# Filler products on TensorE in the last token steps and the plan, and a new order of GpSimd's residual sum and list scatters

## The chip, the cores and the metric

One of the eight cores of a Trainium2 chip runs the whole kernel. The metric is the device time of one execution in microseconds; less is better. TensorE has a granted clock with two levels, 1.2 and 2.4 GHz; the profile gives it as a share of the full one (0.50 and 1.00).

## The reference

The kernel computes one pre-norm decoder layer over `x` of 64 sequences, 64 positions and 256 features, which is 4096 tokens. It has three parts, each added to a residual:

1. `x = x + attn(layernorm(x))`: linear attention with 16 heads of 16 features. q and k are products of two small projections, scores are `q k^T` under a causal mask without softmax, the head outputs are normalised and projected by `wo`.
2. `x = x + xattn(layernorm(x), ctx)`: for each token a 16 by 16 softmax over its own heads (`einsum('bshd,bsgd->bshg')`), then the values and a projection.
3. `x = x + ffn(layernorm(x))`, which is `h = rmsnorm(.)`, `out = residual + routed + shared`:

```python
topk_w, topk_ids = jax.lax.top_k(softmax(h @ gate_w.T), 4)     # weights normalised to sum 1
buf[expert, pos] = h[token]                                    # 32 experts, up to 1024 rows each
act = silu(g) * u                                              # g, u = split(buf @ w13)
routed[token] += (act @ w2) * weight
shared = silu(h @ shared_gate_w) * (h @ shared_up_w) @ shared_down_w
```

All of it is float32.

## The kernel before, in words

The tokens are 32 tiles of 128 (`NT = 32`). Everything up to the routing is one software pipeline, written out flat: `pipeline(eng, step)` calls `step` for n = 0 to 36 on every engine, and in step n a part of the work with lag `A0, A1, A2, T1, T2, C = 0..5` handles tile n - lag. `st.on(lag)` says whether that tile exists. So in steps 33 to 36 the pipeline drains: the work of lag `A2` ends with step 33, that of `T1` with step 34, that of `T2` with step 35, and step 36 has only `C` left. `C` is the last part of a tile: the second residual, two normalisations, the shared expert, the gate, and for each token the slots in the experts' row lists.

The five engines run their own instruction lists in order and meet by semaphores. In `C` of one tile the order is:

- VectorE adds the projection `Wo_ps` to the residual (L943), takes its statistics, makes `y` (L959) and `hrow` (L972).
- TensorE transposes `hrow` into the bank `TB` (L504), ScalarE copies it to `hT`. TensorE makes the shared expert's two products (L574) and the gate's logits (L509 to `TB`).
- ScalarE makes the sigmoid; VectorE takes the best four experts, makes `act_s` (L1038), and `topf`, `oh`, `mask_h` (L1040, L1042, L1048). TensorE multiplies `act_s` by `w_sd` (L636) and counts positions (L641, L642).
- VectorE waits for these and for GpSimd's `res_ok`, makes `pk` (L1062), adds to the residual (L1064), and by a chain of short operations makes `slot` (L1101).
- GpSimd waits for `slot_ok` and scatters the tile's rows to the experts' buffers in device memory, four indirect DMAs (L1268), and the token numbers to the lists, four more (L1275).

GpSimd's `step` has, in this order: the sum `resid + y` of lag `C` (L1283), which gives `res_ok`; the sum of the bias `resid + b_x` of lag `A2` (L1286); the wait for `slot_ok`; four row scatters; four list scatters. So the sum of step n + 1 stands behind the list scatters of step n.

TensorE's `step` has between its groups the weighted values of lag `T2` (`weighted`, L529, in two halves), the scores of lag `T1` (`scores`, L518), and the projection of `att` by `W_o` (L509 to `S`), which VectorE's L943 of the next step reads. `TA` is the bank for the projections `v_ps` and `kv_ps`; the latter is last read by VectorE's L1054 in step 33 (`kv_cp`).

After the pipeline comes the plan: TensorE counts rows by expert (L663), VectorE derives blocks (L1110 to L1117), TensorE (L665 to L668), VectorE (L1119 to L1127), TensorE (L673, L675), and VectorE writes `eid`, the expert of each of the 160 row blocks (L1130). SyncE waits for `eid_ok` and for `h_sent`, which counts the landed row scatters of all tiles, and then loads blocks of rows to `xg` (L440). TensorE waits for `eid_ok` and the experts' weights and runs `step2` over the 160 blocks (L504, L708, L719): transposes, two projections, silu, one projection. GpSimd scatters the results (L1314). Last, VectorE weighs and sums four results per token (L1205 on), and SyncE writes them out.

Of the kernel before, what the change touches and what calls it, by code (L numbers as in the profile page):

```python
# [30 lines left out]
D = 256  # L31
# [4 lines left out]
TOPK = 4  # L36
# [9 lines left out]
def decoder_layer_kernel(nc, a, out):  # L46
    NB, _, _ = a["x"].shape
    T = NB * L
    NT = T // P
# [21 lines left out]
    with ExitStack() as ctx:  # L71
# [410 lines left out]
        def _(pe):  # L482
# [24 lines left out]
            def project(bank, lhs, w, done, biased=False):  # L507
                for k in range(KC):
                    last = mm(bank, lhs[:, k, :], w[:, k], start=(k == 0 and not biased), stop=(k == KC - 1))  # L509
                last.then_inc(s[done], 1)  # L510

            def scores(st, first, last):

                if st.on(T1):
                    for c in range(first, last):
                        for j in range(4):
                            r = slice(PADW * j, PADW * (j + 1))
                            done = mm(KK[r, c * PADW:(c + 1) * PADW], q_t[r, c].rearrange("p h t -> p (h t)"),  # L518
                                      k_t[r, c].rearrange("p h t -> p (h t)"), start=True, stop=True)
                    if last == NP:  # L520
                        done.then_inc(s["sc_ps"], 1)
# [21 lines left out]
            def step(st):  # L543
                if st.on(A1):
                    st.wait("xT_ok", A1)
                    st.wait("x1T_ok", A2 + 1)
                    features(st, QQ, 0, "q_ps")
                    st.wait("kp_ok", A1 + 1)
                    st.wait("scm_ok", T1 + 1)
                    features(st, KK, 2, "k_ps")  # L550
                if st.on(T2):
                    st.wait("prt_ok", T2)
                    st.wait("vs_ok", T2)
                    st.wait("qf_ok", A1)
                    st.wait("ao_ok", T2 + 1)
                    st.wait("x1T_ok", T1)
                    weighted(st, 0, 8)
# [3 lines left out]
                if st.on(C):  # L561
                    st.wait("h_ok", C)
                    st.wait("acc_ok", C + 1)
                    st.wait("pk_ok", C + 1)
                    flip(TB, hrow[:, st.par(C), :], "hT_ps")
                if st.on(A2):
                    st.wait("oT_ok", A2)
                    st.wait("attT_ok", T2 + 1)
                    project(S[:, 3, 0:D], oT, w_o, "wo_ps")
# [6 lines left out]
                weighted(st, 8, NP)  # L576
                if st.on(C):
                    project(TB[:, D:D + E], hT, w_gate, "gu_ps")
                if st.on(A1):
                    st.wait("qf_ok", A1)  # L580
                    st.wait("kf_ok", A1)
                    st.wait("oT_ok", A2)
                    st.wait("Q_cp", A2 + 1)
                    st.wait("x2_ok", C)
                    st.wait("x1_ok", A2)


                    for b in range(2):
                        for c in range(KC):
                            for j in range(4):  # L590
                                r = slice(32 * j, 32 * j + 32)
                                last = mm(S[:, j, (b * KC + c) * L:(b * KC + c + 1) * L],  # L592
                                          kblk[r, c * 2 + b].rearrange("p m l -> p (m l)"), qf[r, c, b * L:(b + 1) * L],
                                          start=True, stop=True)
                    last.then_inc(s["s_ps"], 1)
# [37 lines left out]
                if st.on(C):  # L633
                    st.wait("act_ok", C)
                    st.wait("topi_ok", C)
                    mm(TB[:, 0:D], act_s[:], w_sd[:], start=True, stop=True).then_inc(s["dn_ps"], 1)  # L636
                    st.wait("mask_ok", C)
                    st.wait("seen_ok", C + 1)

# [19 lines left out]
            pipeline(pe, step)  # L659


            pe.wait_ge(s["seen_ok"], NT)
            mm(TA[0:E, 0:1], seen[:, 0, :], ones_h[:, 0:1], start=True, stop=True).then_inc(s["table_ps"], 1)  # L663
            pe.wait_ge(s["table_ok"], 1)
# [24 lines left out]
            def expert(st, lag):  # L689
                return pe.value_load(eid[0:1, bass.ds(st.tile(lag), 1)], min_val=0, max_val=E - 1)  # L690

            held = {}

            def step2(st):
# [521 lines left out]
        def _(g):  # L1216
# [52 lines left out]
                        out=expert_rows_d, out_offset=bass.IndirectOffsetOnAxis(ap=slot[:, st.par(C), k:k + 1], axis=0),  # L1269
                        in_=hrow[:, st.par(C), :], in_offset=None).then_inc(h_sent[st.par(C)], 16)  # L1270

            def enter(st, ks):

                for k in ks:
                    gp.indirect_dma_start(  # L1275
                        out=list_d, out_offset=bass.IndirectOffsetOnAxis(ap=slot[:, st.par(C), k:k + 1], axis=0),
                        in_=tid[:, st.par(C), k:k + 1], in_offset=None).then_inc(sent[st.par(C)], 16)

            def step(st):
                if st.on(C):  # L1280

                    st.wait("y_ok", C)
                    tt(row(st, C), row(st, C), y[:], ALU.add).then_inc(s["res_ok"], 1)  # L1283
                if st.on(A2):
                    st.wait("x1n_ok", A2)
                    tt(row(st, A2), row(st, A2), b_x[:, 3, :], ALU.add).then_inc(s["bo_ok"], 1)  # L1286
                if st.on(C):
                    if st.fixed and st.n == C:
                        g.wait_ge(z_in, 16 * FILLS)
                    st.wait("slot_ok", C)  # L1290
                    gate(g, s["tick"])
                    enter_rows(st, range(TOPK))
                    enter(st, range(TOPK))

            pipeline(g, step)
            gp.iota(spare, pattern=[[P, MT]], base=SPARE, channel_multiplier=1, **small).then_inc(s["spare_ok"], 1)


# [91 lines left out]
```

## Time and profile before

| | us |
|---|---|
| median of three runs | 1020.39 |
| lowest and highest of them | 1015.22, 1020.46 |
| the profiled execution | 1020.43 |
| its span, first to last instruction | 1018.6 |
| mean granted clock of TensorE | 0.921 |

| engine | busy us | share of the span |
|---|---|---|
| TensorE, matmul | 863.3 | 85% |
| TensorE, weight load | 728.5 | 72% |
| VectorE | 734.9 | 72% |
| ScalarE | 500.2 | 49% |
| GpSimd | 459.1 | 45% |

The token steps take the time up to about 676 us, the plan from there to 684 us, the experts' blocks run from 689 to about 948 us, and the sums of the results fill the rest. A row of the timeline gives the start of an instruction (or of several alike) and its length. Square brackets hold the idle time of that engine just before it and what ended it. One float32 product of the program stands as two matmul instructions for each block of weights. "issue" means that nothing the profile shows was waited for.

### The profile page before, as it was taken

How to read it: one execution, taken by the hardware profiler on the slowest of the kernel's cores; microseconds unless marked ns; L12 is line 12 of the kernel's file. 1: busy time of each engine (PE TensorE's matmuls, PEld its weight loads, DVE VectorE, ACT ScalarE, POOL GpSimd, SP SyncE). 2: the span in 40 equal slices, each digit the busy share in tenths (PEclk: the TensorE clock that was granted, in tenths of full speed). 3: DMA queues.
4: the chain of work that ended last, by engine and by line, in shares of the span. 5: the costliest groups of instructions: out<-in, count | busy, mean ns of one | idle time of the engine just before them, and what ended most of it. 6: DMA issues, size and time to landing. Idle time of an engine off the chain costs nothing.

```text
span 1018.6 us, 39309 instructions
## 1 busy us (share of the span) xinstructions
PE 863.3 (85%) x14715; PEld 728.5 (72%) x14715; DVE 734.9 (72%) x2231; ACT 500.2 (49%) x1478; POOL 459.1 (45%) x516
## 2 busy tenths in 40 slices
PE   2888988999999999999999997749999999999000
PEld 2666777777878788787787875538999999899000
DVE  3245877888888888888888887636666666565698
ACT  2444544555655656556565653214555555555000
POOL 4000334554545536455354554664666666566100
PEclk9888999999999999999999999558999999999555
DMA  9999664111111111111111122415555555554797
GB/s 316 427 422 416 199 153 153 49 35 31 47 35 44 39 30 50 35 44 38 31 50 34 44 66 64 126 44 143 172 171 168 172 172 172 159 170 151 259 319 267
DMA packets 82629, 140.50 MB, mean 138 GB/s; under 512 B 14097, under 2 KB 66961, under 8 KB 80401
## 3 DMA queue, kind: packets, MB, share of 16 engines
q1 hardware_dynamic: 59984, 65.55, 21.8%
q0 software_dynamic: 17920, 37.84, 10.9%
q10 hardware_dynamic: 4544, 34.64, 8.2%
q8 instruction: 121, 1.98, 1.0%
q14 instruction: 60, 0.48, 0.2%
HBM read 62.29 MB, written 75.69 MB: 135 GB/s over the span
## 4 chain that ended last, share of the span: by engine, by line
PE 65%; issue 12%; POOL 8%; DVE 8%; DMA 3%; ACT 2%; ACTq 1%; DVEq 0%; SPq 0%; another core or an unknown queue 0%; POOLq 0%
PE TA L509 9%; PE S L509 8%; POOL results L1314 6%; PE QQ L529 5%; PE QQ L538 5%; PE KK L538 5%; PE KK L518 4%; PE S L592 3%; PE QQ L708 3%; PE KK L708 3%; PE TB L574 3%; PE S L719 3%; DVE w L1209 3%; PE S L625 2%; PE QQ L504 2%
## 5 line engine op out<-in xcount | busy, mean ns | idle before, releaser
L1268 POOL DMA_INDIRECT expert_rows<-hrow,slot x128 | 124.0, 969 | 246.1 <-DVE slot L1101 205.9
L1314 POOL DMA_INDIRECT results<-v_s,rows_u x160 | 153.4, 959 | 104.4 <-issue 84.2
L1275 POOL DMA_INDIRECT token_lists<-tid,slot x128 | 125.5, 981 | 39.0 <-issue 39.0
L719 PE MATMUL S<-w,ao 128*128 x320 | 96.4, 383 | 0.3 <-DVE ao L1164 0.3
L708 PE MATMUL QQ<-kblk,pr_t 128*128 128x128 f32 x640 | 85.5, 277 | 1.3 <-DVE kblk L1159 1.3
L708 PE MATMUL KK<-kblk,v_t 128*128 128x128 f32 x640 | 84.9, 276 | 0.0
L708 PEld LDWEIGHTS QQ<-kblk,pr_t 128*128 128x128 f32 x640 | 78.6, 194 | 1.6 <-DVE kblk L1159 1.6
L708 PEld LDWEIGHTS KK<-kblk,v_t 128*128 128x128 f32 x640 | 78.2, 193 | 0.2
L529 PE MATMUL QQ<-pr_t,v_s 32*32 32x32 f32 x4096 | 61.1, 198 | 19.7 <-issue 10.5
L750 ACT COPY pr_t<-w 128x512 f32 x80 | 49.5, 618 | 54.8 <-issue 42.4
L529 PEld LDWEIGHTS QQ<-pr_t,v_s 32*32 32x32 f32 x4096 | 49.1, 109 | 35.8 <-issue 17.5
L518 PEld LDWEIGHTS KK<-w 32*32 32x32 f32 x4096 | 43.0, 106 | 41.9 <-issue 41.6
L750 ACT COPY v_t<-w 128x512 f32 x80 | 49.5, 619 | 41.4 <-issue 41.3
L1170 DVE COPY v_s<-S 128x256 f32<-128x256 f32 x160 | 66.5, 416 | 4.3 <-DMA results<-v_s,rows_u 3.7
L509 PE MATMUL TA<-w,c_t 128*128 128x512 f32 x128 | 68.0, 657 | 0.4 <-issue 0.4
L538 PEld LDWEIGHTS QQ<-xT,w 128*128 128x128 f32 x512 | 65.0, 199 | 2.6 <-ACT xT L750 0.8
L538 PE MATMUL QQ<-xT,w 128*128 128x128 f32 x512 | 65.2, 283 | 0.5 <-ACT xT L750 0.5
L538 PE MATMUL KK<-xT,w 128*128 128x128 f32 x512 | 62.7, 275 | 1.6 <-issue 1.2
L1286 POOL TENSOR_TENSOR resid<-resid,b_x 128x256 f32<-128x256 f32 x32 | 23.4, 732 | 84.8 <-ACT x1n L763 84.8
L538 PEld LDWEIGHTS KK<-xT,w 128*128 128x128 f32 x512 | 59.9, 192 | 1.9 <-issue 1.9
L1164 DVE TENSOR_TENSOR ao<-QQ,ao 128x128 f32<-128x128 f32 x80 | 23.3, 292 | 46.9 <-ACT ao L867 46.8
L1164 DVE TENSOR_TENSOR ao<-KK,ao 128x128 f32<-128x128 f32 x80 | 23.3, 292 | 46.5 <-ACT ao L867 46.4
(221 smaller groups left out, 2087.8 us busy)
## 6 DMA issues: line engine op xcount, KB each, us to landing
expert_rows<-resid ACTq DMA_DIRECT2D x16, 2048.0 KB, 32.7
soft<-expert_rows SPq DMA_DIRECT2D x160, 128.0 KB
w<-results SPq DMA_DIRECT2D x32, 512.0 KB, 4.7
w<-in_w SPq DMA_DIRECT2D x5, 2048.0 KB
c_t<-in_ctxT SPq DMA_DIRECT2D x32, 128.0 KB
out<-soft SPq DMA_DIRECT2D x32, 128.0 KB, 3.5
results<-v_s,rows_u POOLq DMA_INDIRECT x160
expert_rows<-hrow,slot POOLq DMA_INDIRECT x128
```

Of the source, the lines that this page charges most:

```text
L509: last = mm(bank, lhs[:, k, :], w[:, k], start=(k == 0 and not biased), stop=(k == KC - 1))
L518: done = mm(KK[r, c * PADW:(c + 1) * PADW], q_t[r, c].rearrange("p h t -> p (h t)"), k_t[r, c].rearrange("p h t -> p (h t)"), start=True, ...
L529: done = mm(QQ[r, c * PADW:(c + 1) * PADW], v_s[r, st.par(T2), c, :], pr_t[r, c, :], start=True, stop=True)
L538: last = mm(bank[:, (f * KC + c) * P:(f * KC + c + 1) * P], w_f[:, n + f, k, c * P:(c + 1) * P], xT[:, k, :], start=(k == 0), stop=(k == K ...
L708: last = mm(bank[:, half * P:(half + 1) * P], stage[st.par(1)][:, k, half * FF:(half + 1) * FF], xgT[:, st.par(1), k, :], start=(k == 0), ...
L719: mm(S[:, st.par(2, 4), 0:D], ag[:, st.par(2), :], w2[:, bass.ds(e, 1), :].rearrange("p o d -> p (o d)"), start=True, stop=True).then_inc( ...
L750: nc.scalar.copy(dst_, src).then_inc(s[done], 1)
L1164: tt(ag[:, st.par(1), :], (QQ, KK)[st.par(1)][:, FF:2 * FF], sg[:, st.par(1), :], ALU.mult).then_inc(s["ag_ok"], 1)
L1170: nc.vector.tensor_copy(eo[:, st.par(2, 4), :], S[:, st.par(2, 4), 0:D]).then_inc(s["eo_ok"], 1)
L1268: gp.indirect_dma_start(out=expert_rows_d, out_offset=bass.IndirectOffsetOnAxis(ap=slot[:, st.par(C), k:k + 1], axis=0), in_=hrow[:, st.pa ...
L1275: gp.indirect_dma_start(out=list_d, out_offset=bass.IndirectOffsetOnAxis(ap=slot[:, st.par(C), k:k + 1], axis=0), in_=tid[:, st.par(C), k: ...
L1314: gp.indirect_dma_start(out=results_d, out_offset=bass.IndirectOffsetOnAxis(ap=rows_u[:, st.tile(SCATTER):st.tile(SCATTER) + 1], axis=0), ...
```

## The change

There are two edits.

TensorE gets products whose results nobody reads. `keep_busy(n)` multiplies the 128 by 128 identity by 256 columns of `w_v` into `TA`, n times. It is called in steps 35 and 36 only (`draining`): 3 times in step 35 and 7 times in step 36 ahead of the weighted values' place; 2 times behind the transpose of `hrow`; 3 times behind the gate's logits; once behind the product with `w_sd`. It is called 4 times behind the pipeline, ahead of the wait for `seen_ok`. Eight more of the same product go to `TB` behind the waits for `eid_ok` and the experts' weights. In step 35 TensorE first waits for `kv_cp` of the last tile, so that `TA` is free. These are 34 products.

On GpSimd the list scatters of a tile move from the end of its own step to the next step, between the sum `resid + y` and the sum of the bias. Those of the last tile follow behind the pipeline. The row scatters stay where they are.

```diff
+            def keep_busy(count_):
+                for _ in range(count_):
+                    mm(TA[:, 0:D], ident[:], w_v[:, 0, :], start=True, stop=True)
...
                     features(st, KK, 2, "k_ps")
+                draining = st.n >= NT + T1
+                if st.n == NT + T1:
+                    pe.wait_ge(s["kv_cp"], NT)
+                if draining:
+                    keep_busy(3 if st.n == NT + T1 else 7)
                 if st.on(T2):
...
                     flip(TB, hrow[:, st.par(C), :], "hT_ps")
+                    if draining:
+                        keep_busy(2)
...
                     project(TB[:, D:D + E], hT, w_gate, "gu_ps")
+                    if draining:
+                        keep_busy(3)
...
                     mm(TB[:, 0:D], act_s[:], w_sd[:], start=True, stop=True).then_inc(s["dn_ps"], 1)
+                    if draining:
+                        keep_busy(1)
...
             pipeline(pe, step)
...
+            keep_busy(4)
             pe.wait_ge(s["seen_ok"], NT)
...
+            for _ in range(8):
+                mm(TB[:, 0:D], ident[:], w_v[:, 0, :], start=True, stop=True)
             held = {}
...
-            def enter(st, ks):
+            def enter(st, lag, ks):
...
                     tt(row(st, C), row(st, C), y[:], ALU.add).then_inc(s["res_ok"], 1)
+                if st.on(C + 1):
+                    enter(st, C + 1, range(TOPK))
                 if st.on(A2):
...
                     enter_rows(st, range(TOPK))
-                    enter(st, range(TOPK))
 
             pipeline(g, step)
+            enter(Step(g, STEPS // 2, STEPS % 2), C + 1, range(TOPK))
```

## Rows read from the trace of the kernel before

**Rows 1.** Busy time by stretch: TensorE, weight load, VectorE, ScalarE, GpSimd; then clock, DMA

```profile
636.00:642.00 6.00, 5.33 (x141) 4.51 (x142) 3.06 (x7) 0.87 (x3) 4.48 (x6) 0.50 0.27 90
643.00:645.00 2.00, 1.24 (x23) 0.58 (x12) 2.00 (x9) 0.98 (x5) 1.67 (x3) 1.00 0.02 0
646.00:693.00 47.00, 26.47 (x275) 19.69 (x276) 21.42 (x96) 9.03 (x26) 24.98 (x27) 0.50 0.34 93
```

**Rows 2.** Waits of TensorE from 120 to 628 us: for VectorE, in total, times, longest

```profile
PE KK L538 <- DVE soft L1086: 0.4, 1, 0.4
```

**Rows 3.** Timeline, TensorE, steps 32 and 33, at the full clock

```profile
602.81 1.05 PE L574 MATMUL TB<-hT,w_sgu 128*128 128x128 f32 x8
...
604.67 0.63 PE L509 MATMUL TB<-w_gate,hT 128*128 128x32 f32 x4
...
613.28 0.60 PE L636 MATMUL TB<-w_sd,act_s 128*128 128x256 f32 x2
613.71 0.18 PE L641 MATMUL TB<-mask_h,before 128*128 128x32 bf16 x1
...
630.70 0.75 PE L518 MATMUL KK<-w 32*32 32x32 f32 x64
```

**Rows 4.** Timeline, TensorE, steps 35 and 36 and the first block

```profile
651.33 1.08 PE L529 MATMUL QQ<-pr_t,v_s 32*32 32x32 f32 x64 [1.80 <-DVE pr_t L952]
652.62 0.69 PE L504 MATMUL TB<-ident,hrow 128*128 128x128 f32 x2 [0.21 <-DVE hrow L972]
653.77 2.07 PE L574 MATMUL TB<-hT,w_sgu 128*128 128x128 f32 x8 [0.46 <-ACT hT L750]
...
656.78 1.06 PE L509 MATMUL TB<-w_gate,hT 128*128 128x32 f32 x4
...
666.89 0.69 PE L504 MATMUL TB<-ident,hrow 128*128 128x128 f32 x2 [3.09 <-DVE hrow L972]
...
672.77 1.22 PE L636 MATMUL TB<-w_sd,act_s 128*128 128x256 f32 x2 [1.96 <-DVE act_s L1038]
...
688.92 0.66 PE L504 MATMUL TA<-ident,soft 128*128 128x128 f32 x2 [4.88 <-DMA soft<-expert_rows]
```

**Rows 5.** Timeline, VectorE, steps 33, 35 and 36 and the plan's end

```profile
631.13 0.29 DVE L1062 TENSOR_TENSOR pk<-oh,TB 128x128 f32<-128x128 f32 x1 [0.94 <-POOL resid L1283]
...
631.95 0.68 DVE L1072 TENSOR_REDUCE mx<-KK 128x16 f32<-128x512 f32 x1
...
659.66 0.76 DVE L1040 CAST topf<-topi 128x4 f32<-128x4 uint32 x1
660.45 0.74 DVE L1042 TENSOR_TENSOR oh<-expert_row,topf 128x128 f32<-128x128 f32 x1
...
672.63 0.16 DVE L1040 CAST topf<-topi 128x4 f32<-128x4 uint32 x1
672.83 0.29 DVE L1042 TENSOR_TENSOR oh<-expert_row,topf 128x128 f32<-128x128 f32 x1
...
675.34 0.29 DVE L1062 TENSOR_TENSOR pk<-oh,TB 128x128 f32<-128x128 f32 x1 [1.74 <-POOL resid L1283]
...
684.08 0.31 DVE L1130 CAST eid<-S 2x160 int32<-2x160 f32 x1 [2.69 <-PE S L675]
```

**Rows 6.** Timeline, GpSimd, steps 35 and 36: first row scatters, residual sums

```profile
660.29 0.75 POOL L1283 TENSOR_TENSOR resid<-resid,y 128x256 f32<-128x256 f32 x1
664.52 0.98 POOL L1268 DMA_INDIRECT expert_rows<-hrow,slot  x1 [3.49 <-DVE slot L1101]
...
674.51 0.74 POOL L1283 TENSOR_TENSOR resid<-resid,y 128x256 f32<-128x256 f32 x1
677.84 0.98 POOL L1268 DMA_INDIRECT expert_rows<-hrow,slot  x1 [2.59 <-DVE slot L1101]
```

**Rows 7.** SyncE's wait for the landed row scatters: duration in ns, start

```profile
L436 SPq EVENT_SEMAPHORE  x1: 28/28/28, 684.1 to 684.1; - x1
```

**Rows 8.** List scatters: shortest, median, longest in ns

```profile
L1275 POOL DMA_INDIRECT token_lists<-tid,slot x128: 954/958/1206, 120.6 to 686.7; - x128
```

More of the change, by code:

```diff
@@ L1270, in enter_rows @@
                         in_=hrow[:, st.par(C), :], in_offset=None).then_inc(h_sent[st.par(C)], 16)
-            def enter(st, ks):
+            def enter(st, lag, ks):
                 for k in ks:
                     gp.indirect_dma_start(
-                        out=list_d, out_offset=bass.IndirectOffsetOnAxis(ap=slot[:, st.par(C), k:k + 1], axis=0),
-                        in_=tid[:, st.par(C), k:k + 1], in_offset=None).then_inc(sent[st.par(C)], 16)
+                        out=list_d, out_offset=bass.IndirectOffsetOnAxis(ap=slot[:, st.par(lag), k:k + 1], axis=0),
+                        in_=tid[:, st.par(lag), k:k + 1], in_offset=None).then_inc(sent[st.par(lag)], 16)
             def step(st):
@@ L1287, in step @@
                 if st.on(C):
-                    if st.fixed and st.n == C:
+                    if st.n == C:
                         g.wait_ge(z_in, 16 * FILLS)
```

## The prediction

> **What bounds the kernel now.** I read the page first: TensorE is busy 85% of the span, but its mean granted clock is only 0.921. So I asked for the clock by stretch. The end of the token steps, the plan and the first blocks run at half clock: 0.50 over the whole of 646 to 693 us, with TensorE busy only 26.5 of 47 us [rows 1]. The waits of TensorE come next: from 120 to 628 us it waited for VectorE for 0.4 us in all [rows 2], so the full steps are bound by TensorE itself, and what moves on VectorE or GpSimd there is hidden. From step 33 on it is the other way round: the timeline shows TensorE idle 1.80 us before the weighted values of step 35, 3.09 before step 36's transpose, 1.96 before `w_sd`, and 4.88 before the first block [rows 4]. There the chain runs TensorE, ScalarE, VectorE, and once through GpSimd. VectorE's rows show the GpSimd part: `pk` waited 0.94 us in step 33 and 1.74 in step 36 for the residual sum [rows 5]. Last I read the handover to the blocks: SyncE passes the wait for landed row scatters at 684.1 [rows 7], VectorE starts `eid` at 684.08 and ends at 684.39 [rows 5]. Both are ready within 0.3 us, so the first block comes earlier only if both do. Behind it TensorE bounds 160 equal blocks; they and the final sums are untouched and just start earlier.
>
> **The change, part by part.** The sum follows the first difference between the two kernels to that handover.
>
> (a) Step 33. The sum `resid + y` no longer stands behind four list scatters, so `pk` starts up to 0.94 us earlier [rows 5]. But `mx` at 631.95 reads the scores that TensorE ends at 630.70 + 0.75 = 631.45 [rows 3, 5]; with some 0.07 for the signal it starts at 631.52. Gain 0.43. Ends: 0 and 0.94.
>
> (b) Step 34, a collision. In step 35 `topf` took 0.76 us and `oh` 0.74, while GpSimd's sum ran from 660.29 to 661.04; in step 36, without it, 0.16 and 0.29 [rows 5, 6]. That is 0.60 + 0.45 = 1.05 us on the way to `mask_h`. Step 34 has the same pair. With the new order the sum runs about 5 us earlier, right behind the row scatters, when VectorE waits for TensorE. Gain 1.05. Ends: 0 (it hits another VectorE operation on the chain) and 1.05.
>
> The Trainium skill, "SBUF — State Buffer", section "SBUF: two separate sides", has VectorE and GpSimd take turns on one exclusive pair of ports, so the later one is blocked; the trace agrees with 0.76 against 0.16 us.
>
> (c) Step 35, filler and clock. One filler costs 0.43 us at the full clock, the distance of 613.28 and 613.71 [rows 3], and twice that, 0.86, at half; an unqueued one takes 0.60 or 1.22 [rows 3, 4]. Three cover the 1.80 us: 1.3 at full, 2.6 at half, so between nothing and 0.8 late. With them TensorE has no pause from about 646 to 655. It got the full clock back in the trace after 638 to 642 of nearly unbroken work: busy 5.33 of 6 us at 0.50, then 1.00 [rows 1]. So I expect full clock between 649 and 654. Then the shared expert's products take 1.05 for 2.07 and the gate's 0.63 for 1.06 [rows 3, 4]: 1.45 us less. The two fillers behind the transpose take 0.86 + 0.22 for the transpose, against a copy that is ready after about 0.9: 0.2 late. Gain 1.45 - 0.2 = 1.25; I take 1.2. The three behind the gate (1.3) lie under the 1.96 in which `act_s` is made [rows 4], the one behind `w_sd` under `mask_h`. Ends: 1.5, if the clock is back at 649; -1.6, if it comes after 655: three first fillers 0.6 late and the two others 1.0 late.
>
> (d) Step 35, the collision as in (b): 1.05.
>
> (e) Step 36, GpSimd's own cadence. Up to here `slot` of step 35 comes 0.43 + 1.05 + 1.2 + 1.05 = 3.7 us earlier, and the row scatters with it. Before, the next row scatters started 677.84 - 664.52 = 13.32 us later [rows 6]. Now they can start once GpSimd has done four row scatters, the sum and four list scatters. Eight scatters took 674.51 - 664.52 = 9.99; the sum adds 0.74 and one gap of 0.3: 11.03. Gain 2.3. The other side must keep up: full clock in step 36 saves 1.45 again, the end of the wait for GpSimd about 1.0 of the 1.74 (the rest goes to TensorE's position counts), so `slot` could come 3.7 + 1.45 + 1.0 + 0.3 = 6.4 earlier, against 6.0 by GpSimd. The seven fillers (3.0 at full) lie under the 3.09 plus the time by which `W_o` ends sooner. Ends: 1.3, if the clock is half in step 36; 2.6.
>
> (f) Handover. Row scatters now land last: 684.1 less 6.0 = 678.1, and the first load follows it at once instead of at 684.39. Gain 0.3. The plan is hidden by this: `eid` also gains from the clock, less 0.3 us for the four fillers ahead of `seen_ok`, and is ready near 677.
>
> (g) First blocks. Eight fillers take 3.4 at full, 6.9 at half, in a gap of 4.88 that grows by the 1 us between `eid` and the landing. If they end with full clock granted, the first blocks save up to 1.3; if the clock falls again in the rest, nothing; at half they are up to 1 us late. I take 0.
>
> (h) The list scatters, 128 in both kernels, start later by one sum; the lists of the last tile follow its rows as before. The bias sum comes behind four scatters, and its reader `x2` is three steps away. Cost 0. In full steps this is covered by TensorE's own work [rows 2].
>
> Sum: 0.43 + 1.05 + 1.2 + 1.05 + 2.3 + 0.3 = 6.3 us. The profiled execution took 1020.43, 1.8 more than its span, and 0.04 above the median. Forecast 1020.4 - 6.3 = 1014.1 us, its own range 1012.5 to 1015.6.
>
> **Rivals.**
>
> R1, the clock comes too late for step 35. TensorE still has short pauses there, and 26.5 busy of 47 us kept it at half [rows 1]. Then (c) is -1.6 instead of 1.2: 1014.1 + 2.8 = 1016.9. Against it: three of the pauses are filled. 22%.
>
> R2, the fillers hold half clock and stand in the way; slower. Each takes 0.86. Step 35 loses 0.8, 1.0 and 3 x 0.86 - 1.96 = 0.6; step 36 loses 7 x 0.86 - 3.09 = 2.9, then 1.0, 0.6 and 0.7 behind `w_sd`; the four ahead of `seen_ok` 0.8; the eight 6.9 - 4.9 = 2.0: together 10.4. The new order still gives 0.43 + 1.05 + 1.05 + 1.0 = 3.5. Net +6.9: 1027.3. It decides wherever full clock is not granted by step 36. Against it speaks the release at 642 in a less dense stretch [rows 1]. 6%.
>
> R3, faster by more. One of three runs took 1015.22, 5.2 less than the others, so something outside this change comes and goes; less 6.3 that is 1008.9, and (g) at its upper end gives 1012.8. I put 1010.5 for the case. 12%.
>
> R4, list scatters slowed. They now lie beside VectorE's work of another part of the step, and (e) has them on the path. The slowest of 128 took 1206 ns, the median 958 [rows 8]: four times 0.25 is 1.0 us, so 1015.1. 6%. The Trainium skill warns of this on the page "SBUF — State Buffer", section "SBUF: two separate sides": scatters from GpSimd's queue starve while VectorE holds the ports, 620 ns growing to about 3100; an estimate by that page is 4 x 2.5 = 10 us later. The trace has scatters beside VectorE in every step and none above 1206 ns.
>
> **How the numbers follow.** Forecast 54%, R1 22%, R2 6%, R3 12%, R4 6%. A measurement of this kernel tells 0.5% (5.1 us) from no change, so faster means under 1015.3. Of the forecast 85% lies below it, all of R3, half of R4: 0.46 + 0.12 + 0.03 = 0.61. Slower is R2, 0.06. The same is the rest, 0.33. For 8 in 10, I leave out R2, the outer half of R3 and the upper edge of R1: 1010.0 to 1018.3.
>
> **What would show it.** Granted clock 1.00 from about 652 to 672 us; `topf` and `oh` at 0.16 and 0.29 us in steps 34 and 35; no wait of `pk` for GpSimd; row scatters of the last step 11.0 us behind those before, with no wait for `slot` ahead; SyncE's first load released by landed rows, near 678 us; equal time between blocks. I am wrong if the clock is still 0.50 in step 36, if the first load comes after 681, or if the token steps before 620 us change their length.

## The result, and the profile after

The changed kernel took 1001.65 us (median of four runs, 998.42 to 1008.13) against 1017.81 for the kernel before on the same chip. The ratio, taken over all runs, is 0.9869, with a 95% interval of 0.9824 to 0.9913 (the quotient of the two medians is 0.984). Two repetitions with more runs gave 0.9905 [0.9874, 0.9935] and 0.9888 [0.9862, 0.9915]. So the change is worth 1.0 to 1.3%, about 10 to 13 us, where 6.3 were forecast: faster, as said, but 1001.65 lies 8.4 us below the lower end of the range. The two repetitions have medians of 1010.68 (12 runs), just inside the range, and 1008.48 (six), just below it.

Single executions scatter more than that difference suggests: 35 runs of the kernel before, beside the first repetition, lie between 1009.97 and 1025.48 us. A profile shows one of them. I therefore compare lengths of steps and stretches over several profiles, and the times only by their ratios.

The span of the profiled execution is 1006.4 us for 1018.6. The stretches that answer to [rows 1] (after its two times: length; busy time of TensorE, weight load, VectorE, ScalarE, GpSimd; then clock, DMA share, GB/s), kernel after:

```profile
634.00:644.00 10.00, 9.26 (x214) 7.61 (x214) 6.46 (x24) 1.93 (x7) 6.43 (x7) 0.50 0.15 44
647.00:664.00 17.00, 15.16 (x204) 12.58 (x203) 8.56 (x40) 4.76 (x18) 13.03 (x14) 1.00 0.48 164
664.00:672.00 8.00, 5.77 (x30) 4.10 (x31) 4.29 (x26) 0.23 (x2) 5.94 (x7) 0.91 0.11 35
672.00:678.00 6.00, 5.60 (x16) 4.36 (x17) 0.31 (x1) 2.52 (x3) 4.77 (x6) 0.55 0.39 73
```

The clock came to 1.00 for steps 35 and 36. It was at half in step 34 and again in the plan, from 670.6 to 677.4, in spite of eight products there. TensorE's timeline of the same stretch (start, length, out<-in, then in brackets the idle time before and what ended it) answers to [rows 4]:

```profile
644.71 2.46 PE L514 MATMUL TA<-w_v,ident 128*128 128x256 f32 x6
647.10 0.95 PE L533 MATMUL QQ<-pr_t,v_s 32*32 32x32 f32 x64
...
649.15 1.05 PE L585 MATMUL TB<-hT,w_sgu 128*128 128x128 f32 x8
650.82 0.63 PE L509 MATMUL TB<-w_gate,hT 128*128 128x32 f32 x4
...
655.38 3.19 PE L514 MATMUL TA<-w_v,ident 128*128 128x256 f32 x14
...
659.43 0.44 PE L504 MATMUL TB<-ident,hrow 128*128 128x128 f32 x2 [0.86 <-DVE hrow L990]
...
663.98 0.70 PE L649 MATMUL TB<-w_sd,act_s 128*128 128x256 f32 x2 [0.62 <-DVE act_s L1056]
...
673.58 5.61 PE L709 MATMUL TB<-w_v,ident 128*128 128x256 f32 x16 [0.40 <-DVE eid L1148]
679.20 0.44 PE L504 MATMUL TA<-ident,soft 128*128 128x128 f32 x2
```

The three fillers of step 35 (six matmul instructions) took 2.46 us because they still ran mostly at half clock, and the weighted values behind them already 0.95. From there everything runs at the full clock: 1.05 for the shared expert's products, 0.63 for the gate's. Ahead of the weighted values the idle 1.80 us of [rows 4] are gone, the 3.09 and 1.96 became 0.86 and 0.62, and the eight products fill what was 4.88. VectorE's rows answer to [rows 5]:

```profile
625.90 0.29 DVE L1080 TENSOR_TENSOR pk<-oh,TB 128x128 f32<-128x128 f32 x1
628.22 0.73 DVE L1096 TENSOR_SCALAR route<-pos 128x4 f32<-128x4 f32 x1
640.47 0.16 DVE L1058 CAST topf<-topi 128x4 f32<-128x4 uint32 x1
640.67 0.29 DVE L1060 TENSOR_TENSOR oh<-expert_row,topf 128x128 f32<-128x128 f32 x1
665.29 0.29 DVE L1080 TENSOR_TENSOR pk<-oh,TB 128x128 f32<-128x128 f32 x1 [0.51 <-PE TB L657]
673.21 0.31 DVE L1148 CAST eid<-S 2x160 int32<-2x160 f32 x1 [2.68 <-PE S L691]
```

`pk` waits for GpSimd no more, and `topf` and `oh` are short. But the small `route` of step 33 now takes 0.73 us. GpSimd's timeline, answering to [rows 6], shows why:

```profile
628.18 0.74 POOL L1306 TENSOR_TENSOR resid<-resid,b_x 128x256 f32<-128x256 f32 x1
657.27 0.96 POOL L1286 DMA_INDIRECT expert_rows<-hrow,slot  x1 [0.99 <-DVE slot L1119]
662.05 0.73 POOL L1301 TENSOR_TENSOR resid<-resid,y 128x256 f32<-128x256 f32 x1
668.03 0.96 POOL L1286 DMA_INDIRECT expert_rows<-hrow,slot  x1 [0.30 <-issue]
```

The groups of SyncE's wait for landed rows and of the list scatters (shortest/median/longest in ns, first and last start), answering to [rows 7, 8]:

```profile
L436 SPq EVENT_SEMAPHORE  x1: 28/28/28, 674.3 to 674.3; - x1
...
L1293 POOL DMA_INDIRECT token_lists<-tid,slot x128: 954/958/1218, 122.3 to 676.9; - x128
```

The bias sum starts at 628.18, `route` 0.04 us later, and it ends with the sum: the collision moved from `topf` and `oh` to `route`. The Trainium skill, "SBUF — State Buffer", section "SBUF: two separate sides", says that whichever of the two engines starts first keeps the shared ports for its whole instruction. The rows agree, with 0.73 us against 0.17 and 0.16 for the same `route` in the next two steps. The row scatters of the last tile start 10.76 us behind the ones before, with no wait for `slot`, as step (e) had it. The scatters are as long as before.

### The profile page after: what moved, and what is told of

The parts are those of the page before. It is cut to its first block, busy times and chain, and to the rows that moved or that the text cites. A ratio compares the mean times of both kernels' runs of the same rounds, so it can differ in the third digit from the quotient of the medians.

```text
span 1006.4 us, 39445 instructions
## 1 busy us (share of the span) xinstructions
PE 867.1 (86%) x14783; PEld 735.1 (73%) x14783; DVE 738.9 (73%) x2231; ACT 500.5 (50%) x1478; POOL 459.8 (46%) x516
## 4 chain that ended last, share of the span: by engine, by line
PE 74%; issue 8%; DVE 8%; POOL 4%; DMA 2%; ACT 2%; ACTq 1%; DVEq 0%; POOLq 0%; SPq 0%
PE TA L509 9%; PE S L509 8%; PE QQ L533 5%; PE QQ L542 5%; PE QQ L726 5%; PE KK L726 5%; PE S L737 5%; PE KK L542 5%; PE KK L522 5%; PE S L605 3%; DVE w L1227 3%; POOL results L1334 3%; PE TB L585 3%; PE QQ L504 2%; PE TB L504 2%
## 5 line engine op out<-in xcount | busy, mean ns | idle before, releaser
L533 PE MATMUL QQ<-pr_t,v_s 32*32 32x32 f32 x4096 | 56.6, 195 | 16.5 <-issue 8.2
L533 PEld LDWEIGHTS QQ<-pr_t,v_s 32*32 32x32 f32 x4096 | 47.0, 106 | 29.5 <-issue 15.3
L522 PE MATMUL KK<-w 32*32 32x32 f32 x4096 | 51.6, 197 | 9.8 <-issue 9.7
```

The lines of the kernel that those rows point to most:

```text
L533: done = mm(QQ[r, c * PADW:(c + 1) * PADW], v_s[r, st.par(T2), c, :], pr_t[r, c, :], start=True, stop=True)
```

## The experiments

Each row gives the edit against the changed kernel, unless it says otherwise.

**The halves of the change.** `order` has the new GpSimd order and none of the added products, `fill` the reverse.

```diff
 order:
-                if draining:
-                    keep_busy(...)
...
 fill:
-                if st.on(C + 1):
-                    enter(st, C + 1, range(TOPK))
...
                     enter_rows(st, range(TOPK))
+                    enter(st, range(TOPK))
```

> Only GpSimd's new order, no filler. Theory A: the waits of pk for the sum go (0.4 and 1.0 us) and the two collisions (1.05 each), 3.5 us together, ratio 0.9966. Theory B: the order is what shortens the full steps, 8 us or more, ratio 0.992 or less.

Measured: 0.9949 [0.992, 0.9978]. Theory A's 0.9966 lies in the interval, and theory B's 0.992 just at its edge.

> Only the 34 fillers, GpSimd in its old order. Theory A: step 35 gains 1.5 us by the clock and the first blocks 1.4; step 36 gains nothing, since GpSimd's eight scatters, the sum and the chain to slot behind it still take 13.3 us from row scatter to row scatter. 3 us together, ratio 0.997; the sum of the two halves is less than the whole. Theory B': the fillers alone give 8 us or more, ratio 0.992 or less.

Measured: 1.001 [0.998, 1.0039], no gain in time, where 3 us were expected. VectorE's and GpSimd's timeline in `fill` show why the gain is small:

```profile
657.15 0.75 POOL L1301 TENSOR_TENSOR resid<-resid,y 128x256 f32<-128x256 f32 x1
657.99 0.29 DVE L1080 TENSOR_TENSOR pk<-oh,TB 128x128 f32<-128x128 f32 x1 [2.21 <-POOL resid L1301]
660.49 0.98 POOL L1286 DMA_INDIRECT expert_rows<-hrow,slot  x1 [2.59 <-DVE slot L1119]
671.16 0.29 DVE L1080 TENSOR_TENSOR pk<-oh,TB 128x128 f32<-128x128 f32 x1 [3.18 <-POOL resid L1301]
673.66 0.98 POOL L1286 DMA_INDIRECT expert_rows<-hrow,slot  x1 [2.59 <-DVE slot L1119]
```

TensorE had less to wait for, and `pk` waited longer: 2.21 and 3.18 us for GpSimd's sum behind the list scatters, so the rows still follow each other by 13.17 us (13.32 before). In `order` that wait is gone, but the clock is at half. TensorE's timeline in step 35:

```profile
658.04 2.08 PE L574 MATMUL TB<-hT,w_sgu 128*128 128x128 f32 x8 [0.46 <-ACT hT L750]
...
661.27 1.06 PE L509 MATMUL TB<-w_gate,hT 128*128 128x32 f32 x4
```

and the busy times and clock (0.62) of `order` from step 33 to the first blocks:

```profile
626.00:702.00 76.00, 54.12 (x819) 42.05 (x808) 43.66 (x173) 19.71 (x60) 41.55 (x45) 0.62 0.34 94
```

From the `slot` of step 32 to the first scatter of results, the kernel before took 81.4 us on average (with `null`, below), `order` 78.5, `fill` 79.3, and the kernel after 74.1 on average of its three profiles. The halves give 2.9 and 2.1, together they give 7.3: each removes the limit that the other one runs into. Step 36 shows it best: 13.31 us before, 12.15 in `order`, 13.17 in `fill`, 10.52 after. The times say the same less exactly. Against the same runs of the kernel before, the repetition `again` (below) gained 9.7 us, `order` 5.2, and `fill` lost 1.0, each within about 3 us. The 2.1 us of `fill` lie at the edge of its interval.

**Repetitions and a null run.** `again` and `again2` are the changed kernel unaltered, `null` the kernel before unaltered.

> The changed kernel once more, unaltered. Theory A (the change itself gives some 8 us from step 33 to the first blocks, and the rest of what was measured is spread between executions): the ratio of medians to the kernel before is 0.990 to 0.993. Theory B (the change also shortens the full token steps before 600 us): 0.985 to 0.988 again, and the trace has its step 33 earlier by 3 us or more.

> The kernel before, unaltered, as a kernel of its own, to see what two executions of one program differ in. Both theories: ratio 1.000 within its interval. Theory A: its trace has the start of step 33 somewhere else than 619.6 us, by 1 to 4 us, with other waits marked issue in the full steps. Theory B: within 1 us of 619.6.

Measured: 0.9905 [0.9874, 0.9935] and 0.9991 [0.9964, 1.0019]. `again` came out as theory A has it, and theory B's sign is missing: `slot` of step 32 comes at 619.98 in its trace, no earlier than in `null`. `again2` went with the last kernels below:

> The changed kernel unaltered once more, beside the two others and on their chip. From the traces: 7.6 us from the slot of step 32 to the first result scatter, 2.8 us in steps 11 to 31 by the period, together 10.4 us, ratio 0.990. If the first timing (0.987) was typical: 0.987 or less.

Measured: 0.9888 [0.9862, 0.9915], near the 0.990 of the traces. The pair `before` and `null` also shows how far one profile can be trusted: `slot` of step 32 comes at 617.75 in one and at 620.00 in the other without any edit. Differences of that size ahead of step 33 mean nothing.

**The eight products in the plan's wait.**

```diff
-            for _ in range(8):
-                mm(TB[:, 0:D], ident[:], w_v[:, 0, :], start=True, stop=True)
```

> The changed kernel without the eight fillers ahead of the first block. Theory E (the eight bring the full clock to the first blocks): the time from the first block's transpose to the first result scatter is 10.6 to 11.5 us as in the kernels without fillers, against 9.2 and 10.7 with them; the whole is 1 us slower than the changed kernel. Rival: the first blocks are bound by the loads, and nothing changes.

Measured: 0.9945 [0.9917, 0.9972]; in its profile the stretch from the `slot` of step 32 to the first result scatter is 75.26 us, 1.2 longer than in the kernel after. From the first block's transpose to that scatter it took 10.97 us, against 9.22, 10.67 and 10.47 in the three profiles of the kernel after and 10.63 and 11.43 before. Over all the kernels with row scatters it is 9.22 to 10.67 with the eight products and 10.63 to 11.49 without. The full clock came at 677.4 in the kernel after, ahead of the first block at 679.20; in `no_eight` at 687.1, 4.6 us behind the first block, and before at 693.4, 4.5 us behind it. So theory E holds, with somewhat under 1 us. By the ratios the difference to `again` is 4 us, but the profiles support only about 1; the intervals of the two ratios overlap from 0.9917 to 0.9935, so I count 1 us.

**Which scatters matter in the full steps.** The kernels before, `null` and `fill` have undisturbed full steps of 17.88 to 17.92 us, the kernels with the new order 17.74 to 17.78. Two kernels ask where 0.12 us per step come from. `lists_late` puts the four list scatters behind the bias sum; `no_rows` leaves out the row scatters and both waits for them (SyncE's, and VectorE's ahead of `hrow`), and the experts compute on zeros.

```diff
 lists_late:
-                if st.on(C + 1):
-                    enter(st, C + 1, range(TOPK))
                 if st.on(A2):
...
+                if st.on(C + 1):
+                    enter(st, C + 1, range(TOPK))
 no_rows:
-                    enter_rows(st, range(TOPK))
...
-                sp.wait_ge(h_sent[par], 16 * TOPK * (NT // 2))
...
-                    if st.on(C + 2):
-                        v.wait_ge(h_sent[st.par(C)], st.dma(C + 2) * TOPK)
```

> The changed kernel with GpSimd's list scatters one place later: residual sum, bias sum, then the lists of the tile before. What it tells: in the full steps the second half of the weighted values (64 products of 32x32) took 0.90 us with the old order, 0.77 with the new one, and the period went from 17.90 to 17.76. Theory F (small products run slower while GpSimd issues scatters beside them; now none lies beside the second half): second half 0.68 like the scores, period 17.67, some 2 us less than the changed kernel. Theory P (what moved the period is the collision of GpSimd's sums with VectorE's dl): dl falls from 1.03 to 0.21 us, and the period falls by more than 0.2 us even if the second half stays at 0.77.

Measured: 0.989 [0.9857, 0.9923]; full steps 17.93 us, where theory F expected 17.67 and theory P a fall by more than 0.2: neither period came. (The group itself came at theory F's 0.68, below.)

> The changed kernel without the row scatters and the waits for them; the experts then work on zeros. Theory F: the first half of the weighted values, which lies beside the row scatters, falls from 0.91 to 0.68 us and the period by 0.2 us or more. Theory P: the first half stays 0.91. For the last steps both: the block loads start at eid, near 4 us earlier relative to the slot of step 32 than in the changed kernel, since the landed rows no longer come last.

Measured: 0.9832 [0.9784, 0.988]; full steps 17.68, 0.09 less than after where theory F expected 0.2 or more. The loads did not come 4 us earlier either: SyncE issued the first one 60.7 us behind the `slot` of step 32, and 60.3 to 60.6 in the three profiles of the changed kernel.

The place where the time goes is in TensorE's timeline, in the second of the two groups of 64 products of 32 by 32 (the weighted values). First step 27 of the kernel before, in TensorE's timeline, then VectorE's, then GpSimd's:

```profile
508.11 1.95 PE L538 MATMUL KK<-xT,w 128*128 128x128 f32 x16
510.31 1.00 PE L529 MATMUL QQ<-pr_t,v_s 32*32 32x32 f32 x64 [0.25 <-issue]
...
514.27 0.96 PE L529 MATMUL QQ<-pr_t,v_s 32*32 32x32 f32 x64
515.16 0.63 PE L509 MATMUL TB<-w_gate,hT 128*128 128x32 f32 x4
...
522.34 0.75 PE L518 MATMUL KK<-w 32*32 32x32 f32 x64
```

```profile
507.39 0.15 DVE L1101 TENSOR_TENSOR slot<-dst_row,over 128x4 uint32<-128x4 f32 x1
...
509.62 0.48 DVE L964 SCALAR_TENSOR_TENSOR qf<-QQ,f_b,tq 128x256 f32<-128x256 f32 x1
...
523.14 0.69 DVE L1072 TENSOR_REDUCE mx<-KK 128x16 f32<-128x512 f32 x1 [0.52 <-PE KK L518]
...
525.29 0.15 DVE L1101 TENSOR_TENSOR slot<-dst_row,over 128x4 uint32<-128x4 f32 x1
```

```profile
513.45 0.96 POOL L1275 DMA_INDIRECT token_lists<-tid,slot  x1 [0.30 <-issue]
514.71 0.95 POOL L1275 DMA_INDIRECT token_lists<-tid,slot  x1 [0.31 <-issue]
```

The same step after, TensorE and GpSimd (`slot` to `slot` is 505.17 to 522.93 there, 17.76 us for 17.90):

```profile
512.06 0.81 PE L533 MATMUL QQ<-pr_t,v_s 32*32 32x32 f32 x64
```

```profile
510.92 0.75 POOL L1301 TENSOR_TENSOR resid<-resid,y 128x256 f32<-128x256 f32 x1
511.84 0.98 POOL L1293 DMA_INDIRECT token_lists<-tid,slot  x1 [0.17 <-issue]
513.13 0.96 POOL L1293 DMA_INDIRECT token_lists<-tid,slot  x1 [0.30 <-issue]
```

Two things are to be read here. First, the step is a loop. The weighted values at 510.31 overwrite `QQ`, which VectorE's `qf` reads until 509.62 + 0.48 = 510.10; they follow it by 0.21 us in the median of every one of the kernels. TensorE's projections had ended at 508.11 + 1.95 = 510.06. So TensorE waits 0.25 us for VectorE here, though the profile books it as "issue". In the median full step this gap is 0.05 us, in both kernels; it is up to 1.1 us in single ones, and the start still follows `qf` by 0.21. From `mx` to `qf` VectorE needs 4.37 us in every kernel, and `mx` starts 0.05 behind the end of the scores. The period is then TensorE's work from the weighted values to the end of the scores, 12.79 us before and 12.66 after, plus 0.05 + 4.37 + 0.48 + 0.21: 17.90 and 17.77. These are the measured ones. TensorE's own work between the end of the scores and the weighted values takes only 0.05 us less than this way through VectorE, so the two tie.

Second, TensorE's own part of the loop got shorter: from the start of the second weighted values to the next group the medians over 200 to 600 us are 0.90 before, in `null` 0.90 and in `fill` 0.89; 0.77 after, 0.76 to 0.79 in `again`, `order`, `no_eight` and `more_fill`. That is the 0.12. (The lengths in the rows run to the end of the last product and are 0.07 longer.) Before, one list scatter ends beside these 64 products and the next starts 0.44 us into them (514.71 against 514.27). After, one started 0.22 us ahead of them (511.84 against 512.06) and runs beside nearly all of them; none starts within. In `lists_late` no scatter is beside the second weighted values (TensorE's and GpSimd's timeline):

```profile
509.65 0.75 PE L533 MATMUL QQ<-pr_t,v_s 32*32 32x32 f32 x64
...
517.52 0.75 PE L522 MATMUL KK<-w 32*32 32x32 f32 x64
```

```profile
517.12 0.96 POOL L1293 DMA_INDIRECT token_lists<-tid,slot  x1 [0.30 <-issue]
```

and VectorE's, with the group of `dl` (shortest/median/longest in ns) below:

```profile
518.57 0.69 DVE L1090 TENSOR_REDUCE mx<-KK 128x16 f32<-128x512 f32 x1 [0.68 <-PE KK L522]
```

```profile
L1054 DVE TENSOR_SCALAR dl<-top x32: 205/592/603, 108.3 to 659.0; 128x4 f32<-128x4 f32 x32
```

The group is at 0.68 (median), and yet the period is 17.93. The lists now lie beside the second scores, and `mx` starts 0.29 behind their end (median) for 0.05: 17.77 - 0.09 + 0.24 = 17.92. So the gain was real and was lost again in the next place. `no_rows` was to show whether the row scatters lengthen the first weighted values. It can't, as GpSimd's other work comes earlier there, and a list scatter starts 0.35 us into that group (its TensorE and GpSimd timeline):

```profile
504.52 0.90 PE L531 MATMUL QQ<-pr_t,v_s 32*32 32x32 f32 x64
```

```profile
504.87 0.98 POOL L1289 DMA_INDIRECT token_lists<-tid,slot  x1 [0.15 <-issue]
```

The group takes 0.90 us for 0.96 to 1.00 in the other kernels. All 13 traces together say more. Of the groups of 64 between 200 and 600 us, 148 had a scatter beside them that had started at least 0.3 us earlier, with none starting within: every one took 0.75 us, as do nearly all without a scatter (378 of 398 stay under 0.80). Where a scatter had started 0.1, 0.15 or 0.2 us ahead, the median is 0.88, 0.85 and 0.82; where one started 0.3 to 0.65 us into the group, 331 of 334 took more than 0.80, 0.98 in the median. So what goes with the longer groups is the start of a scatter, not its length.

The line of `dl` above speaks against theory P, a port collision at `dl`. `dl` took 0.79 us before, 1.03 after and 0.59 in `lists_late` (medians); the period went 17.90, 17.77, 17.93. It is longer where the step is shorter.

**A quiet place for both groups.** `quiet` keeps scatters away from the second weighted values and from the second scores in steps 6 to 32.

```diff
+                calm = C + 1 <= st.n <= NT
+                if calm:
+                    st.wait("gu_ps", C)
                 if st.on(C + 1):
-                    enter(st, C + 1, range(TOPK))
+                    enter(st, C + 1, range(2 if calm else TOPK))
                 if st.on(A2):
...
+                if calm:
+                    enter(st, C + 1, range(2, TOPK))
```

> The changed kernel, but in steps 6 to 32 GpSimd waits for the gate's logits (gu_ps) ahead of the list scatters, makes two of them, then the bias sum, then the other two. So they lie between the groups of small products (half two of the weighted values at 6.9 to 7.6 us behind slot, the scores at 11.1 and at 14.7 us), not beside them. Theory F, as it stands after lists_late (a scatter beside a group of small products makes that group longer: 0.13 us by the second half, 0.17 us by the second scores): second half 0.68, no late mx, period 17.67 against 17.76, 2 us over all. Rival: in lists_late the late mx had another cause than the scatters, or VectorE's loop sets the period: 17.76 or more.

Measured: 0.9824 [0.9795, 0.9853]; full steps 17.68, as expected from the 0.68 us of the group. Step 27, TensorE's and GpSimd's timeline:

```profile
504.23 0.75 PE L533 MATMUL QQ<-pr_t,v_s 32*32 32x32 f32 x64
```

```profile
505.83 0.98 POOL L1293 DMA_INDIRECT token_lists<-tid,slot  x1 [1.97 <-PE TB L509]
```

The products end at 504.98, the first scatter starts at 505.83. The gain over `again2`, on the same chip, is 5.7 us by the medians, where 0.09 us in some 26 steps make 2.3. The rest may lie in steps 6 to 10, from `slot` of step 5 to that of step 10: 95.2 us in `quiet`, 95.1 in `quiet_fill`, 95.9 in `no_rows`, and 99.5 to 103.6 in the others. What shortens those steps, in which weights are still being loaded, no run separates.

**More fillers.** `more_fill` starts them two steps earlier; `quiet_fill` joins both.

```diff
-                draining = st.n >= NT + T1
+                draining = st.n >= NT + A2
...
-                    keep_busy(3 if st.n == NT + T1 else 7)
+                    keep_busy({NT + A2: 7, NT + T1: 3, NT + T2: 7}[st.n])
```

(With five more products in step 33, behind waits that free `TA`.)

> The changed kernel with fillers in steps 33 and 34 too: 5 ahead of the weighted values of step 33, 7 ahead of those of step 34, and there also the 2, 3 and 1 at the other three places. In the changed kernel the clock is 0.50 for some 10 us from the start of step 34 on. Theory C (half clock costs 1.45 us or more in each C step that it covers): step 33 to 35 shorten by 2 to 3 us together, the clock 1.00 through step 34. Rival: the chain through VectorE hides it, or fillers held at half clock delay step 34: no gain or 1 us slower.

Measured: 0.9907 [0.9876, 0.9937], no better than the change itself in time. The mechanism is there, with half the size: the line below has clock 1.00 from 618 to 650, and step 34 takes 13.17 us for 14.6, where 2 to 3 us were expected over steps 33 to 35:

```profile
618.00:650.00 32.00, 27.92 (x679) 21.98 (x678) 28.16 (x96) 10.38 (x35) 19.45 (x21) 1.00 0.34 81
```

The kernel after had a mean of 0.79 from 617 to 645. The stretch up to the first result scatter is 72.76 us, 1.3 less than after, which 0.3% intervals can't show.

> The same together with the fillers of more_fill in steps 33 and 34. If both gains hold, 2 us by the period and 1.3 us by step 34: ratio to the kernel before 0.987. If the spread between executions is all that lists_late and more_fill showed, it measures as the changed kernel does, 0.990.

Measured: 0.9797 [0.9772, 0.9823], median 998.06 us. It has the lowest median and beats both kernels of the comparison; from `quiet` it is not told apart, as the intervals overlap. In its profile step 34 takes 13.19 us, but step 35 12.97 for 11.4, so the stretch of 74.1 us is no shorter than in the changed kernel.

## Why the prediction was right or wrong

The terms, in us. Lengths are between the `slot` of one step and the next; before is the mean of the kernel before and `null`, after the mean of three profiles of the changed kernel.

| term | predicted | before | after | measured |
|---|---|---|---|---|
| (a) step 33, `pk` | 0.43 | 16.33 | 15.31 | 1.0 |
| (b) step 34, collision | 1.05 | 15.05 | 14.55 | 0.5 |
| (c), (d) step 35 | 2.25 | 13.75 | 11.41 | 2.3 |
| (e) step 36, rows to rows | 2.3 | 13.32 | 10.77 | 2.55 |
| (f) rows to first block | 0.3 | 10.96 | 10.92 | 0.0 |
| (g) first block to first result | 0 | 11.03 | 10.12 | 0.9 |
| (h) undisturbed full step | 0 | 17.90 | 17.77 | 0.12; worked out for 26: 3.1 |

**Up to the handover** the sum was right, though not by its terms: 6.3 forecast, and 6.4 measured from the `slot` of step 32 to the first block, on average of the profiles. (e) was right in mechanism and nearly in size: GpSimd's cadence sets the last step, and it is 10.76 us against 11.03 worked out: the gap between sum and scatter is 0.17 instead of 0.3, and one of the scatters in the sum's 9.99 had taken 1.10 us for 0.96.

**(a) was too small**: the step is 16.34 and 16.32 us long in the two profiles of before, both with the clock at half for a part of it (621.7 to 625.1 in `before`; 0.90 in the mean of the step). In `again` and `order`, with the same dip, it is 15.38 and 15.39. That is 0.94, the whole wait of `pk`, and not the 0.43 by which `mx` was to move: the limit I had put in, the end of the scores at 631.45, moved along. In the two other profiles of after there is no dip, but `route` loses 0.57 us to the bias sum, and the step takes 15.28.

**(b) and (d) were too large.** `topf` and `oh` are short in all profiles of after. But the two profiles of before differ: in `before` both collide in steps 34 and 35 (`topf` 0.79 and 0.76 us), in `null` `oh` alone (`topf` 0.15 and 0.16). Step 34, at a mean clock of 0.65 in both, takes 15.38 us in the one and 14.72 in the other: 0.66 less, about what `topf` loses. In `order`, without any collision, it takes 14.53, hardly less than in `null`. Step 35 takes 14.08 in `before` and 13.49 in `order`, both at clock 0.50; `null`'s 13.42 had a clock of 0.63 and tells less. So `topf`'s delay is on the path and `oh`'s is nearly hidden, and `topf`'s comes and goes between executions: 0.8 and 0.2 us in step 34 and 0.6 in step 35, for 1.05 each. The step that put both operations fully on the path failed.

**(c) was too small**: 13.49 in `order` less 11.41 leaves 2.1 for clock and fillers, against 1.2. The clock was back 29.1 to 32.0 us behind the `slot` of step 32 in the three profiles (at 646.7 in the first), where 649 to 654 meant 31.3 to 36.3. What (b) and (d) lost, (a) and (c) found, and so the sum came out: that is luck.

**(f) came at its first place and was lost in the next.** The last row lands 684.1 - 677.84 = 6.26 us behind the first of the four scatters before, and 674.3 - 668.03 = 6.27 after. SyncE then issued the first load 1.31 us later before, where it still needed `eid`, and 1.03 after: that is the 0.3. But from this issue to the first block's transpose it took 3.55 and 3.29 us in the two profiles of before, and 3.89, 3.16 and 3.49 in those after. The eight products explain at most 0.4 of that, in `again2`, where the load landed at 682.34 and the block began at 682.75; in the other two it began 0.04 us behind the landing.

**(g) was mis-sized: 0 against 0.9.** The eight products run mostly at half (0.55 over 672 to 678), but the full clock is granted from 677.4, before the first block starts (in `again` and `again2` from 679.8 and 681.4, with the block at 683.55 and 682.75). The transposes take 0.44 us for 0.66. The upper end of the term, 1.3, was the right neighbourhood; the mean over the two possible outcomes was taken for the value.

**(h) is the step of the prediction that failed.** The premise under "what bounds the kernel now" read: the full steps are bound by TensorE itself, and what moves on VectorE or GpSimd there is hidden. So the term stood at 0. The first half is nearly so. The second does not follow: TensorE's instructions themselves got shorter when GpSimd's scatters moved, and TensorE does follow `qf` in each step. Some 26 steps by 0.12 us are 3.1 us, half as much again as the whole forecast. The reading under the premise was incomplete as well. [rows 2] is one of several lines of its view; two others are

```profile
PE QQ L529 <- issue: 7.3, 9, 1.6
PE QQ L529 <- DVE pr_t L952: 2.5, 1, 2.5
```

The line of `pr_t` is the start of step 33, so TensorE waited for VectorE for more than the 0.4 us that the prediction gives up to 628. The other line is nine gaps in the full steps, 7.3 us together, ahead of the weighted values. Seven of the nine end 0.21 us behind `qf`: they are waits for VectorE under another name.

The 3.1 us are worked out from undisturbed steps; no profile shows them as a sum. From the `slot` of step 10 to that of step 32 it took 403.8, 401.0 and 400.4 us with the old order (`before`, `null`, `fill`), and 399.7, 402.4, 405.2, 403.5, 398.2 and 401.7 with the new one (`after`, `again`, `again2`, `order`, `no_eight`, `more_fill`), 401.8 on average in both. (`again2` and `order` had the clock at half once in that stretch; without them the new order has 400.5.) `lists_late`, with the longest undisturbed step, took 395.2. What disturbs single steps outweighs the 0.12 us, and its cause is open. So the runs show that the step's length changed, and not yet that the time fell by 3.1 us for it. The tail behind the first results is another 0.9 us shorter, with nothing edited in it; between `before` and `null` it differs by 1.3, so that is no finding.

**Where the range failed.** (g) and (h) alone do not put the time outside: 1014.1 - 0.9 - 3.1 = 1010.1 us, and the range began at 1010.0. Two things lie between that and 1001.65. The forecast started from 1020.4, three runs of the kernel before; with a fourth their median is 1017.81, and that of 35 others 1018.75. And the four runs of the changed kernel came out low: twelve more have 1010.68, inside the range, and six 1008.48. The range had no term for the spread between executions, 15.5 us over the 35 runs. That part of the miss is the luck of small samples, in a forecast that gave such samples an accuracy of 0.5%.

The terms add up to 7.3 us seen in the profiles and 10.4 with the 3.1; the ratios give 9.7, 11.4 and 13.3. The first measurement, with four runs, is the highest, and the other two fit the 10.4. But the interval of `again` holds 7.3 as well, and only that of `again2` does not. Rival R3 is the nearest in size, but named another cause (something outside the change, and (g)).

**The rivals.** R1, a clock too late for step 35: no, it came at 646.7. R2, fillers in the way at half clock: the fillers ahead of step 35's weighted values took 2.46 us, mostly at half, but steps 35 and 36 got shorter with them, 13.49 to 11.41 and 12.15 to 10.52 us from `order` to the changed kernel. R4, slower list scatters: no, 954/958/1218 ns against 954/958/1206 [rows 8]. The page of the Trainium skill named in R4, "SBUF — State Buffer", section "SBUF: two separate sides", has such scatters starve while VectorE holds the ports. No run here shows it: the longest list scatter in any profile took 1225 ns.

**What would have shown it**: the prediction named as a mark of error that the token steps before 620 us change their length. The undisturbed ones did, by 0.12 us each, and comparing offsets inside one step of the profile found it.

## What to carry to other kernels

An engine that is busy nearly all the time, with few waits in the list, can still be part of a loop. Take one period and check for each of its long groups what had just ended elsewhere: a start that always follows another engine's end by the same 0.2 us is a wait, even if it is booked as "issue". Read every line of the list of waits, those marked "issue" too. And compare the lengths of the same instructions in different surroundings, before costing a move on another engine at nothing.

In a draining pipeline, filling TensorE's waits and moving the other engine's work off the chain belong together: here each alone gave 2 to 3 us of the stretch, and the two 7. A zero for an unknown between -1 and +1.3 should be counted as wide, and so should a term multiplied by 26 steps. And a range needs the spread between executions in it, for both kernels.

## What the hardware showed that was not expected

Groups of 64 small float32 products (32 by 32) took 0.75 us without a scatter near, and mostly 0.8 to 1.0 with one starting in or just before them, the same instructions at the full granted clock. A scatter that had been under way for 0.3 us cost nothing. This is a pattern over the traces; `lists_late` and `quiet` moved scatters away from the second weighted values and got the 0.75, but no run varied the start of a scatter alone. Whether it is the scatter's fetching, its writes or something else in its first 0.3 us is open.

In `lists_late` VectorE started `mx` 0.29 us behind the end of the scores and in the other kernels 0.05; the reason is not shown either, as that end is modelled in the profile.

Scatters took 0.96 us in the median with 0.30 between them in every kernel, so two sets of four and a sum set a pace of 10.8 us. A VectorE instruction of four elements per partition, 0.16 us long, took 0.73 beside a GpSimd sum that began 0.04 us ahead of it.
